# Latent attention: exponentials by query halves of a pair of key tiles, ScalarE's other tasks behind the second one, key turns at tiles 3 and 7

## The chip, the cores and the metric

The kernel runs on one core of a Trainium2 chip, as one program. The time is device microseconds of one execution; the number given for a kernel is the median of its runs. Profiles show one further execution of the same program, taken by the hardware profiler. TensorE does matmuls (it also loads their weights), VectorE and ScalarE do elementwise work, POOL (GpSimd) does elementwise work on on-chip memory, and SP issues DMAs. Each engine runs its own instructions in order and waits on semaphores.

## The reference, cut to what matters

The program is a two-layer decoder on 32 sequences of 56 tokens of width 256. Each layer has a self-attention, a cross-attention to 1500 context rows of width 64, and an expert layer. Only the cross-attention of the first layer is touched. In it every sequence attends, with 16 heads, to its own 1500 rows, which are rotated by position and serve as keys and as values:

```python
kv_rope = kv_c * cos[None] + _rotate_half(kv_c) * sin[None]
q_r = jnp.einsum('bshq,hqr->bhsr', q_big, W_qr)
k_r = jnp.einsum('bld,hdr->bhlr', kv_rope, W_kr)
scores = jnp.einsum('bhsr,bhlr->bhsl', q_r, k_r)
attn = jax.nn.softmax(scores, axis=-1)
ctx_c = jnp.einsum('bhsl,bld->bhsd', attn, kv_rope)
```

The kernel folds the weights of queries and keys into one matrix per head, so that scores are products of 64-wide queries with the rotated rows, and it leaves out the maximum in the softmax (another path takes over where sums go out of range; it isn't taken here).

## The kernel before

The function is latent_attention, the part between its two smaller blocks. It loops over B = 32 batches (sequences). The 1500 rows of a batch are KT = 12 key tiles of KP = 125 rows. The queries of a batch are 16 heads x 56 tokens = 896 columns, in two halves u = 0, 1 of 448 (8 heads each), each of which fills most of one accumulation bank. Queries and keys are split into a high and a low half-precision part.

For each pair of key tiles (six pairs in a batch) TensorE does, in this order: the score matmuls of the high queries (L1618, four of them: two tiles by two halves), those of the low queries (L1625, four that use half of the array's rows), then the value matmuls (L1585) of the pair before, which multiply the exponentials with the rows. The scores of a pair lie in banks 0 to 3. In the first pair the values are those of the last pair of the batch before, and behind them come that batch's denominators (L1595), ones times the sums of exponentials, into bank 7. At the tiles named in TURNS, behind the values, TensorE also transposes the next batch's keys (L1572, function turn): eight tiles into bank 6 at the first turn, four into bank 7 at the second. The second turn waits first for ct_made, the product of the batch before the present one:

```python
if c == 1 and past(b, 2):
    pe.wait_ge(ct_made, b - 1)
```

turn is called with the next batch, so in batch n this is the product of batch n - 1.

ScalarE takes the exponentials (L1699), one per key tile over both query halves, into one of NPB = 6 buffers. Between them it has tasks for the next batch: the high part of the keys (L1675, function high) behind tile 0, the value rows (L1681, function rows) behind tile 2, and the copies of the transposed keys (L1666, function evacuate) behind tiles 6 and 10.

VectorE adds the exponentials of the tiles up (L1759 for the first two tiles, then L1762 ten times; each raises summed). Between the sums of tiles 2 to 5 it does four steps for the batch before (function attended): the reciprocal of the denominators (L1735), two range tests (L1740, L1743), and the product of values and reciprocal (L1748), which raises ct_made.

POOL rotates the rows of the batch after the next as they land (L1527 to L1535) and makes the low part of the next batch's keys (L1541) once ScalarE has made the high part. SP issues the loads of rows and queries; those of queries wait for the last scores of a batch, and the rows' load stands behind them in the queue.

Semaphores carry the order: s_done (scores), exp_done (exponentials), pv_done (values), summed, den_done, ct_made, kl_made (low keys), kT_done and kT_made (turned keys, copied keys). There is no planner; the order of each engine is written out by hand in the loops below.

Of the kernel before, what the change touches and what calls it, by code (L numbers as in the profile page):

```python
# [8 lines left out]
ACT = mybir.ActivationFunctionType  # L9
# [6 lines left out]
B, T, D = 32, 56, 256  # L16
# [8 lines left out]
KT, KP = 12, 125  # L25
# [5 lines left out]
QSCALE = 64.0  # L31
# [54 lines left out]
def live(i, n=NT):  # L86

    return not isinstance(i, int) or 0 <= i < n
# [1226 lines left out]
def latent_attention(nc, k, t, weights):  # L1315


    with ExitStack() as ctx:
# [125 lines left out]
        with ExitStack() as main:  # L1444
# [38 lines left out]
                sem("denominators_done"), sem("ct_made"), sem("ones_made"), sem("dve"),  # L1483
                sem("good_reduced"), sem("good_counted"))

            TURNS = (5, 9)
            NTURN = len(TURNS)

            def past(i, least=0):
                return not isinstance(i, int) or i >= least  # L1490

            with nc.Block() as block:
# [54 lines left out]
                @block.tensor  # L1547
                def _(pe):
                    with pe.Fori(0, NG) as g:
                        for j in range(8):  # L1550

                            pe.wait_ge(ql_made, g * 16 + (1 + 2 * j))
                            for c in range(2):
                                ins = nc.tensor.matmul(
                                    ps[:, j % 4, 0:GN], A[:, c, 2 * j:2 * j + 2, :].rearrange(
                                        "p h d -> p (h d)"), cols[:, c, ds(g * GN, GN)],
                                    start=c == 0, stop=c == 1)
                            ins.then_inc(q_done, 1)

                    pe.wait_ge(ql_made, QALL)  # L1560
                    pe.wait_ge(ones_made, 1)

                    def turn(b, par, c):

                        pe.wait_ge(kl_made, b + 1)
                        if c == 1 and past(b, 2):

                            pe.wait_ge(ct_made, b - 1)
                        bank = ps[:, 6 + c, :].bitcast(F16)
                        for tt in range(8 * c, min(8 * c + 8, KT)):  # L1570
                            n = tt - 8 * c
                            ins = nc.tensor.transpose(  # L1572
                                bank[:, n * KS:n * KS + KP],
                                kk[:, par, tt].rearrange("p u d -> p (u d)"), id16[0:KP, 0:KP])
                        ins.then_inc(kT_done, 1)

                    def values(b, par, tt):
                        pe.wait_ge(exp_done, b * KT + (tt + 1))
                        if tt == 0:
                            pe.wait_ge(kv_made, b + 1)  # L1580
                        if tt == 0 and past(b, 2):

                            pe.wait_ge(ct_made, b - 1)
                        for u in range(2):
                            ins = nc.tensor.matmul(ps[u * DC:(u + 1) * DC, 4 + par, 0:8 * T],  # L1585
                                                   kv[:, par, tt, :], Pb[:, tt % NPB, u, :],
                                                   start=tt == 0, stop=tt == KT - 1)
                        ins.then_inc(pv_done, 1)

                    def denominators(b, par):  # L1590
                        pe.wait_ge(summed, (b + 1) * (KT - 1))

                        pe.wait_ge(kT_made, (b + 1) * NTURN)
                        for u in range(2):
                            ins = nc.tensor.matmul(ps[u * DC:(u + 1) * DC, 7, 0:8 * T], ones[:],  # L1595
                                                   dsum[:, par, u, :], start=True, stop=True)
                        ins.then_inc(den_done, 1)

                    def body(b, par):
                        if not live(b, B):  # L1600
                            for c in range(NTURN):
                                turn(b + 1, 0, c)
                            return
                        def queries(Q, u, rows=slice(0, P)):
                            return Q[rows, par, 8 * u:8 * u + 8, :].rearrange("p h t -> p (h t)")

                        for pair in range(KT // 2):
                            both = (2 * pair, 2 * pair + 1)
                            for tt in both:
                                if tt == 0:  # L1610

                                    pe.wait_ge(kT_made, (b + 1) * NTURN)
                                    pe.wait_ge(spread[par], 4 * half_count(b, par))
                                if past(b, 1) or tt >= 2:

                                    pe.wait_ge(exp_done, b * KT + (tt - 1))
                                for u in range(2):
                                    nc.tensor.matmul(ps[0:KP, 2 * (tt % 2) + u, 0:8 * T],  # L1618
                                                     kT[:, par, tt, 0:KP], queries(QH, u),
                                                     start=True, stop=False)  # L1620

                            for u in range(2):
                                for tt in both:
                                    rows = slice(0, DC) if tt % 2 == 0 else slice(DC, P)
                                    ins = nc.tensor.matmul(ps[0:KP, 2 * (tt % 2) + u, 0:8 * T],  # L1625
                                                           kT[rows, par, tt, 0:KP],
                                                           queries(QL, u, rows),
                                                           start=False, stop=True)
                                    if u == 1:
                                        ins.then_inc(s_done, 1)  # L1630
                            for tt in (2 * pair - 2, 2 * pair - 1):
                                if pair:
                                    values(b, par, tt)
                                elif past(b, 1):
                                    values(b - 1, (par + 1) % 2, KT + tt)
                            if pair == 0 and past(b, 1):
                                denominators(b - 1, (par + 1) % 2)
                            for tt in (2 * pair, 2 * pair + 1):
                                if tt in TURNS and live(b + 1, B):
                                    turn(b + 1, (par + 1) % 2, TURNS.index(tt))  # L1640

                    over_tiles(pe, body, 1, n=B)
                    values(B - 1, 1, KT - 2)
                    values(B - 1, 1, KT - 1)
                    denominators(B - 1, 1)

                    pe.wait_ge(reduced, 1)
                    nc.tensor.matmul(ps[0:1, 0, 0:1], all_good[0:KP, :], ones[:, 0:1], start=True,
                                     stop=True).then_inc(counted, 1)

                @block.scalar
                def _(act):
# [30 lines left out]
                    def body(b, par):  # L1683
                        if not live(b, B):
# [2 lines left out]
                            for c in range(NTURN):  # L1687
                                evacuate(b + 1, 0, c)
                            return
                        for tt in range(KT):  # L1690
                            act.wait_ge(s_done, b * KT + (tt + 1))

                            if tt >= NPB:
                                act.wait_ge(pv_done, b * KT + (tt - NPB + 1))
                                act.wait_ge(summed, b * (KT - 1) + max(tt - NPB, 1))
                            elif past(b, 1):
                                act.wait_ge(pv_done, b * KT + (tt - NPB + 1))
                                act.wait_ge(summed, b * (KT - 1) + (tt - NPB + 1))
                            nc.scalar.activation(Pb[:, tt % NPB, :, :],  # L1699
                                                 ps[0:KP, 2 * (tt % 2):2 * (tt % 2) + 2, 0:8 * T],  # L1700
                                                 ACT.Exp, scale=1.0 / QSCALE).then_inc(exp_done, 1)
                            if tt == 0 and live(b + 1, B):
                                high(b + 1, (par + 1) % 2)
                            if tt == 2 and live(b + 1, B):
                                rows(b + 1, (par + 1) % 2)
                            if tt - 1 in TURNS and live(b + 1, B):
                                evacuate(b + 1, (par + 1) % 2, TURNS.index(tt - 1))

                    over_tiles(act, body, 1, n=B)

# [1 line left out]
                def _(dve):  # L1712
# [38 lines left out]

                    def body(b, par):
                        for tt in range(1, KT):
                            dve.wait_ge(exp_done, b * KT + (tt + 1))
                            if tt == 1:
                                if past(b, 2):

# [880 lines left out]
```

## Time and profile before

| | us |
|---|---|
| median of 3 runs | 2271.59 |
| lowest and highest | 2271.37, 2271.95 |
| the profiled execution | 2272.24 |
| its span (first to last instruction) | 2270.5 |
| TensorE busy | 1639.4 (72%) |
| VectorE busy | 1619.5 (71%) |
| ScalarE busy | 1038.5 (46%) |
| POOL busy | 732.2 (32%) |

The page gives busy time by engine, then the costliest groups of instructions, by line, with the mean length of one and the idle time of the engine just before them. The batches of the latent attention run from about 490 to 1200 us of the span. Timelines give start and length of each instruction (runs of like ones merged, x4 is four), and in brackets how long the engine stood idle before it and what released it; "issue" is idle time for which the profile shows no wait. A granted clock of 1.00 is 2.4 GHz, 0.50 is 1.2 GHz.

### The profile page before, as it was taken

The page shows a single profiled execution, that of the slowest core. Times are in us where ns is not written, and L with a number is a line of the kernel's source. Part 1 is how long each engine was busy: PE and PEld are TensorE (multiplying, and loading weights), DVE is VectorE, ACT ScalarE, POOL GpSimd, SP SyncE. Part 2 cuts the span into 40 slices and gives each one's busy share as a digit, 9 for nine tenths or more (in the row PEclk, how much of TensorE's full clock was granted, in tenths as well). Part 3 has the DMA queues.
Part 4 walks back from the last instruction along what each step waited for, and adds up shares of the span by engine and source line. Part 5 has one row for each costly group of instructions (what it writes and reads, how often), then busy time and mean ns, then how long its engine had stood idle before and what let it go on. Part 6 is the DMA issues. An engine that isn't in the chain of part 4 may idle for free. (4 is left out here: it accounts for less than half of the span.)

```text
span 2270.5 us, 34114 instructions
## 1 busy us (share of the span) xinstructions
PE 1639.4 (72%) x10424; PEld 932.0 (41%) x10424; DVE 1619.5 (71%) x2595; ACT 1038.5 (46%) x1620; POOL 732.2 (32%) x587
## 2 busy tenths in 40 slices
PE   1444448779999999999997549736666477764993
PEld 0222226433333333333333348724444355543792
DVE  6988882558989889898881664468787556548574
ACT  0333331356566566566650334425555344435362
POOL 1211110023433434334310254524433334425342
PEclk9666665689999999999998679959899799986897
DMA  7800000011111111111100144520000100004234
GB/s 217 266 0 0 0 0 14 7 30 42 34 45 32 43 42 32 45 35 40 44 9 1 33 148 154 163 65 1 0 0 0 26 1 0 0 1 138 89 117 138
DMA packets 78308, 116.32 MB, mean 51 GB/s; under 512 B 11617, under 2 KB 59161, under 8 KB 77811
## 3 DMA queue, kind: packets, MB, share of 16 engines
q1 hardware_dynamic: 70451, 94.00, 14.7%
q0 software_dynamic: 7776, 21.28, 2.7%
q8 instruction: 46, 0.75, 0.1%
q14 instruction: 35, 0.29, 0.0%
HBM read 60.38 MB, written 40.19 MB: 44 GB/s over the span
## 5 line engine op out<-in xcount | busy, mean ns | idle before, releaser
L1699 ACT ACTIVATE lat_Pb<-banks 125x896 f32<-125x896 f32 x384 | 344.9, 916 | 275.4 <-PE banks L1625 264.6
L1762 DVE TENSOR_TENSOR lat_dsum<-lat_dsum,lat_Pb 125x896 f32<-125x896 f32 x320 | 413.0, 1291 | 26.3 <-ACT lat_Pb L1699 20.3
L1585 PE MATMUL banks<-lat_Pb,lat_kv 125*64 125x448 f32 x1536 | 331.7, 553 | 0.0
L1618 PE MATMUL banks<-lat_QH,lat_kT 128*125 128x448 f16 x768 | 204.8, 370 | 48.0 <-ACT lat_Pb L1699 42.6
L1541 POOL TENSOR_TENSOR lat_kk<-lat_rot,lat_kk 125x768 f16<-125x768 f32 x32 | 52.5, 1641 | 405.6 <-ACT lat_kk L1675 405.6
L1618 PEld LDWEIGHTS banks<-lat_QH,lat_kT 128*125 128x125 f16 x768 | 80.4, 136 | 191.0 <-ACT lat_Pb L1699 158.1
L1585 PEld LDWEIGHTS banks<-lat_Pb,lat_kv 125*64 125x64 f32 x1536 | 93.5, 136 | 153.9 <-issue 153.5
L2053 POOL DMA_INDIRECT sent_outputs<-moe_yb,moe_yidx x98 | 94.8, 968 | 118.3 <-ACT moe_yb L2294 103.1
L2189 PE MATMUL banks<-moe_w2d,moe_gT 88*128 (+3 forms) x780 | 102.4, 281 | 17.1 <-DVE moe_gT L2473 13.5
L1625 PE MATMUL banks<-lat_QL,lat_kT 64*125 64x448 f16 x768 | 114.6, 377 | 0.0
L1759 DVE TENSOR_TENSOR lat_dsum<-lat_Pb 125x896 f32<-125x896 f32 x32 | 60.7, 1898 | 74.5 <-ACT lat_Pb L1699 74.5
L1527 POOL TENSOR_TENSOR lat_rot<-lat_raw,lat_cosK 125x768 f32<-125x768 f32 x32 | 63.5, 1983 | 121.5 <-DMA lat_raw<-in_ctx_dram 121.1
L1735 DVE RECIPROCAL lat_rD<-banks 128x448 f32<-128x448 f32 x32 | 94.3, 2946 | 1.1 <-PE banks L1595 1.1
L2189 PEld LDWEIGHTS banks<-moe_w2d,moe_gT 88*128 88x128 f16 (+1 forms) x780 | 76.0, 101 | 32.5 <-issue 22.3
L2045 POOL DMA_INDIRECT sent_rows<-moe_arena,moe_idx x64 | 72.3, 1130 | 50.5 <-DVE moe_idx L2411 31.4
L622 ACT ACTIVATE causal_WTs<-banks 128x512 f32<-128x512 f32 x64 | 35.1, 595 | 102.0 <-PE banks L667 101.9
L2461 DVE COPY moe_xTb<-banks 128x1024 f16<-128x1024 f16 x49 | 33.9, 691 | 64.0 <-PE banks L2156 64.0
L2107 PE MATMUL banks<-moe_xTb,moe_w2i 128*88 128x256 f16 (+1 forms) x588 | 73.5, 275 | 0.0
L749 PE MATMUL banks<-bit_wq,bit_xT 128*128 128x512 f16 x32 | 19.2, 601 | 67.8 <-DVE bit_vf L895 67.2
L392 POOL TENSOR_TENSOR causal_Km<-causal_kT,hmask 128x896 f32<-128x896 f32 x16 | 38.9, 2429 | 80.8 <-ACT causal_qT L543 80.8
L2107 PEld LDWEIGHTS banks<-moe_xTb,moe_w2i 128*88 (+1 forms) x588 | 62.6, 112 | 4.2 <-issue 1.0
L1625 PEld LDWEIGHTS banks<-lat_QL,lat_kT 64*125 64x125 f16 x768 | 36.8, 132 | 64.3 <-issue 64.3
(410 smaller groups left out, 3728.9 us busy)
## 6 DMA issues: line engine op xcount, KB each, us to landing
moe_xb<-sent_rows SPq DMA_DIRECT2D x49, 257.0 KB, 2.9
lat_raw<-in_ctx_dram SPq DMA_DIRECT2D x32, 375.0 KB
moe_arena<-sent_outputs SPq DMA_DIRECT2D x16, 512.0 KB, 7.5
sent_rows<-zero SPq DMA_DIRECT2D x1, 7453.0 KB, 48.6
lat_QH<-lat_QT SPq DMA_DIRECT2D x64, 112.0 KB, 2.2
lat_QL<-lat_QT SPq DMA_DIRECT2D x64, 112.0 KB, 2.2
sent_rows<-zero SPq DMA_DIRECT2D x1, 5140.0 KB, 64.7
sent_outputs<-zero SPq DMA_DIRECT2D x1, 4096.0 KB, 38.5
```

Source lines behind the costliest of these rows:

```text
L1527: s(nc.gpsimd.tensor_tensor(rot[:, par], r, cosK[:], ALU.mult))
L1585: ins = nc.tensor.matmul(ps[u * DC:(u + 1) * DC, 4 + par, 0:8 * T], kv[:, par, tt, :], Pb[:, tt % NPB, u, :], start=tt == 0, stop=tt == KT ...
L1618: nc.tensor.matmul(ps[0:KP, 2 * (tt % 2) + u, 0:8 * T], kT[:, par, tt, 0:KP], queries(QH, u), start=True, stop=False)
L1625: ins = nc.tensor.matmul(ps[0:KP, 2 * (tt % 2) + u, 0:8 * T], kT[rows, par, tt, 0:KP], queries(QL, u, rows), start=False, stop=True)
L1699: nc.scalar.activation(Pb[:, tt % NPB, :, :], ps[0:KP, 2 * (tt % 2):2 * (tt % 2) + 2, 0:8 * T], ACT.Exp, scale=1.0 / QSCALE).then_inc(exp_ ...
L1735: s(nc.vector.reciprocal(rD[:], ps[:, 7, 0:8 * T]))
L1759: ins = nc.vector.tensor_tensor(dsum[:, par], Pb[:, 0], Pb[:, 1], ALU.add)
L1762: ins = nc.vector.tensor_tensor(dsum[:, par], dsum[:, par], Pb[:, tt % NPB], ALU.add)
L2045: nc.gpsimd.indirect_dma_start(xg[:, :], bass.IndirectOffsetOnAxis(ap=idx[:, c, i:i + 1], axis=0), rows[:, i, :], None).then_inc((sent0, s ...
L2053: nc.gpsimd.indirect_dma_start(ytok[:, :], bass.IndirectOffsetOnAxis(ap=yidx[:, n, h:h + 1], axis=0), yb[:, n % 3, h, :], None).then_inc(y ...
L2107: ins = nc.tensor.matmul(ps[0:FP, dst, j * BN:(j + 1) * BN], w[:, u, c, j * FP:(j + 1) * FP], rhs(v, c), start=a + c == 0, stop=a == 2 and ...
L2189: ins = nc.tensor.matmul(dst, gT2[:, n % 2, u, j, h * P:(h + 1) * P], w[:, v, j, :], start=a + j == 0, stop=last and not (gated and b < 0))
```

## The change

Three things change, in the loops of TensorE, ScalarE and VectorE.

The scores of a pair are made by query half: both tiles' high and low products for half 0, one increment of s_done, then the same for half 1. Half u of tile tt lies in bank 2u + tt mod 2. An exponential takes both tiles of a pair for one half, and writes two runs of 448 columns, one in each tile's buffer. Its waits for buffers go by pairs. TensorE's half u of a pair waits for the exponential of half u of the pair before.

ScalarE's tasks for the next batch stand behind the second exponential of a pair: high in pair 0, rows in pair 1, evacuate in the pair that follows a turn. TURNS goes from (5, 9) to (3, 7): the turns stand behind the values that are done in pairs 1 and 3, the copies behind pairs 2 and 4.

The value matmuls and VectorE's sums wait until both exponentials of their pair are done.

```diff
-            TURNS = (5, 9)
+            TURNS = (3, 7)
...
                     def values(b, par, tt):
-                        pe.wait_ge(exp_done, b * KT + (tt + 1))
+                        pe.wait_ge(exp_done, b * KT + (tt // 2 * 2 + 2))
...
-                                if past(b, 1) or tt >= 2:
-
-                                    pe.wait_ge(exp_done, b * KT + (tt - 1))
-                                for u in range(2):
-                                    nc.tensor.matmul(ps[0:KP, 2 * (tt % 2) + u, 0:8 * T],
+                                if past(b, 1) or pair:
+
+                                    pe.wait_ge(exp_done, b * KT + (2 * pair - 1 + u))
+                                for tt in both:
+                                    nc.tensor.matmul(ps[0:KP, 2 * u + tt % 2, 0:8 * T],
                                                      kT[:, par, tt, 0:KP], queries(QH, u),
                                                      start=True, stop=False)
...
-                                    if u == 1:
-                                        ins.then_inc(s_done, 1)
+                                ins.then_inc(s_done, 1)
...
+                        for pair in range(KT // 2):
+                            slot = 2 * pair % NPB
+                            for u in range(2):
+                                act.wait_ge(s_done, b * KT + (2 * pair + u + 1))
+                                if u == 0 and (past(b, 1) or 2 * pair >= NPB):
+                                    act.wait_ge(pv_done, b * KT + (2 * pair + 2 - NPB))
+                                    act.wait_ge(summed, b * (KT - 1) + (
+                                        max(2 * pair + 1 - NPB, 1) if 2 * pair >= NPB
+                                        else 2 * pair + 2 - NPB))
+                                nc.scalar.activation(Pb[:, slot:slot + 2, u, :],
+                                                     ps[0:KP, 2 * u:2 * u + 2, 0:8 * T],
+                                                     ACT.Exp, scale=1.0 / QSCALE).then_inc(exp_done, 1)
+                            if live(b + 1, B):
+                                if pair == 0:
+                                    high(b + 1, (par + 1) % 2)
+                                if pair == 1:
+                                    rows(b + 1, (par + 1) % 2)
+                                if 2 * pair - 1 in TURNS:
+                                    evacuate(b + 1, (par + 1) % 2, TURNS.index(2 * pair - 1))
...
                         for tt in range(1, KT):
-                            dve.wait_ge(exp_done, b * KT + (tt + 1))
+                            dve.wait_ge(exp_done, b * KT + (tt // 2 * 2 + 2))
```

## Rows read from the trace of the kernel before

**Rows 1.** The page's costliest groups, the latent exponentials.

```profile
L1699 ACT ACTIVATE lat_Pb<-banks 125x896 f32<-125x896 f32 x384 | 344.9, 916 | 275.4 <-PE banks L1625 264.6
```

**Rows 2.** Busy us by engine, a steady stretch; PEclk is TensorE's granted clock.

```profile
800.00:900.00 100.00, 94.33 (x512) 33.83 (x512) 87.55 (x68) 60.31 (x74) 36.85 (x23) 1.00 0.16 42
```

**Rows 3.** Timeline of one batch, TensorE and ScalarE: start us, length us, operation.

```profile
802.93 1.21 PE L1618 MATMUL banks<-lat_QH,lat_kT 128*125 128x448 f16 x4
...
806.15 0.92 PE L1595 MATMUL banks<-lat_dsum,lat_ones 125*64 125x448 f32 x4
...
807.00 0.97 PE L1618 MATMUL banks<-lat_QH,lat_kT 128*125 128x448 f16 x4
...
813.89 0.61 PE L1572 MATMUL banks<-id,lat_kk 125*128 125x125 f16 x8
...
814.34 0.92 PE L1618 MATMUL banks<-lat_QH,lat_kT 128*125 128x448 f16 x4
...
816.71 1.00 ACT L1666 ACTIVATE lat_kT<-banks 128x1000 f16<-128x1000 f16 x1
...
817.59 0.92 ACT L1699 ACTIVATE lat_Pb<-banks 125x896 f32<-125x896 f32 x1
...
818.57 0.59 PE L1618 MATMUL banks<-lat_QH,lat_kT 128*125 128x448 f16 x2 [0.61 <-ACT lat_Pb L1699]
...
819.61 0.20 PEld L1585 LDWEIGHTS banks<-lat_Pb,lat_kv 125*64 125x64 f32 x4 [0.33 <-issue]
...
821.27 0.39 PE L1572 MATMUL banks<-id,lat_kk 125*128 125x125 f16 x4
...
824.70 1.21 PE L1618 MATMUL banks<-lat_QH,lat_kT 128*125 128x448 f16 x4
```

**Rows 4.** Timeline of the same batch, VectorE and POOL; last row: next batch.

```profile
807.43 1.88 DVE L1759 TENSOR_TENSOR lat_dsum<-lat_Pb 125x896 f32<-125x896 f32 x1 [2.04 <-ACT lat_Pb L1699]
...
809.68 1.81 POOL L1527 TENSOR_TENSOR lat_rot<-lat_raw,lat_cosK 125x768 f32<-125x768 f32 x1 [1.32 <-DMA lat_raw<-in_ctx_dram]
...
809.73 2.71 DVE L1762 TENSOR_TENSOR lat_dsum<-lat_dsum,lat_Pb 125x896 f32<-125x896 f32 x1 [0.42 <-ACT lat_Pb L1699]
...
820.20 0.61 DVE L1748 TENSOR_TENSOR lat_QT<-banks,lat_rD 128x448 f32 x1
...
841.61 0.61 DVE L1748 TENSOR_TENSOR lat_QT<-banks,lat_rD 128x448 f32 x1
```

**Rows 5.** Timeline of the last batch, TensorE and VectorE.

```profile
1172.63 1.30 PE L1618 MATMUL banks<-lat_QH,lat_kT 128*125 128x448 f16 x4
...
1179.87 0.97 PE L1618 MATMUL banks<-lat_QH,lat_kT 128*125 128x448 f16 x4
...
1182.95 0.97 PE L1618 MATMUL banks<-lat_QH,lat_kT 128*125 128x448 f16 x4
...
1187.27 0.62 DVE L1748 TENSOR_TENSOR lat_QT<-banks,lat_rD 128x448 f32 x1
```

**Rows 6.** Timeline of TensorE after idle gaps, in later stages.

```profile
1335.80 1.47 PE L2189 MATMUL banks<-moe_w2d,moe_gT 88*128 88x256 f16 x12 [2.15 <-DVE moe_gT L2473]
...
1341.71 2.52 PE L2189 MATMUL banks<-moe_w2d,moe_gT 88*128 88x256 f16 x12 [3.14 <-DVE moe_gT L2473]
...
1602.93 0.66 PE L700 MATMUL banks<-id,rot_qk 128*128 128x128 f32 x4 [2.93 <-DVE rot_qk L949]
```

**Rows 7.** Busy us and granted clock just behind two of these gaps.

```profile
1342.00:1345.00 3.00, 3.00 (x16) 2.37 (x15) 2.31 (x6) 2.55 (x6) 2.39 (x3) 0.50 0.65 199
...
1605.00:1611.00 6.00, 5.42 (x21) 2.59 (x24) 4.03 (x6) 1.94 (x4) 5.18 (x4) 0.50 0.00 0
```

**Rows 8.** Timeline of the first batch, ScalarE, POOL and TensorE.

```profile
500.22 0.84 ACT L1675 ACTIVATE lat_kk<-lat_rot 125x768 f16<-125x768 f32 x1 [6.82 <-POOL lat_rot L1535]
...
501.21 1.64 POOL L1541 TENSOR_TENSOR lat_kk<-lat_rot,lat_kk 125x768 f16<-125x768 f32 x1 [1.02 <-ACT lat_kk L1675]
...
506.37 0.97 PE L1618 MATMUL banks<-lat_QH,lat_kT 128*125 128x448 f16 x4
```

More of the change, by code:

```diff
@@ L1608, in body @@
                             both = (2 * pair, 2 * pair + 1)
-                            for tt in both:
-                                if tt == 0:
+                            for u in range(2):
+                                if pair == 0 and u == 0:
                                     pe.wait_ge(kT_made, (b + 1) * NTURN)
                                     pe.wait_ge(spread[par], 4 * half_count(b, par))
-                                if past(b, 1) or tt >= 2:
-                                    pe.wait_ge(exp_done, b * KT + (tt - 1))
-                                for u in range(2):
-                                    nc.tensor.matmul(ps[0:KP, 2 * (tt % 2) + u, 0:8 * T],
+                                if past(b, 1) or pair:
+                                    pe.wait_ge(exp_done, b * KT + (2 * pair - 1 + u))
+                                for tt in both:
+                                    nc.tensor.matmul(ps[0:KP, 2 * u + tt % 2, 0:8 * T],
                                                      kT[:, par, tt, 0:KP], queries(QH, u),
                                                      start=True, stop=False)
-                            for u in range(2):
                                 for tt in both:
                                     rows = slice(0, DC) if tt % 2 == 0 else slice(DC, P)
-                                    ins = nc.tensor.matmul(ps[0:KP, 2 * (tt % 2) + u, 0:8 * T],
+                                    ins = nc.tensor.matmul(ps[0:KP, 2 * u + tt % 2, 0:8 * T],
                                                            kT[rows, par, tt, 0:KP],
@@ L1689, in body @@
                             return
[L1690 to L1707, printed above, removed]
@@ new lines, in body @@
+                        for pair in range(KT // 2):
+                            slot = 2 * pair % NPB
+                            for u in range(2):
+                                act.wait_ge(s_done, b * KT + (2 * pair + u + 1))
[14 more added lines that the diff above has]
+                                    evacuate(b + 1, (par + 1) % 2, TURNS.index(2 * pair - 1))
```

## The prediction

> **What bounds the kernel now.** I read the page's costliest groups first. The reader is to see there that the latent exponentials are a big item, that ScalarE stands idle ahead of them until TensorE's last score matmul [rows 1], and so that TensorE and ScalarE hand work to each other rather than one of them being full. The busy times of a steady stretch say the same: of 100 us TensorE is busy 94, VectorE 88, ScalarE 60, at full granted clock [rows 2]. TensorE is near its limit and VectorE close behind, so a change that takes a stall from TensorE has little room before VectorE is next.
>
> Then the timeline of one batch. I call the first score matmul of a batch S0, and that of its second pair of key tiles S1. S0 comes at 802.93 and the next one at 824.70 [rows 3]: a batch takes 21.77 us. Inside it the stall that the change is about is seen in the pair before 818.57: after the even tile's exponential come the key copy of L1666 at 816.71 and the odd tile's exponential at 817.59, and the odd tile's score matmuls start at 818.57 after 0.61 us of idle TensorE [rows 3]. ScalarE's other tasks stand between the two exponentials and TensorE waits for the second.
>
> Last I followed VectorE through the same batch, since the diff touches a wait of it. It does the first sum at 807.43, the second at 809.73, then the reciprocal for the batch before, three more sums with small operations between them, and at 820.20 the product L1748 that raises ct_made; the other six sums follow [rows 4]. The product goes by sums of the third pair of tiles, and TensorE is then at the end of the fifth: VectorE trails. ct_made comes at 820.81, 17.88 us after S0, and in the next batch at 842.22, 17.52 after its S0 [rows 3, 4]. Call it 17.7. In the kernel before, the second key turn (four transposes, L1572) reaches TensorE at 821.27 [rows 3], 0.46 us after that. This turn has a wait on ct_made for just that product, and passes it by half a microsecond.
>
> **The change part by part.**
>
> 1. Exponentials by query half, tasks behind the second. TensorE now gives ScalarE its first half of a pair after half of the score work, and needs it back a whole pair later. The last batch shows the pace without these stalls, since there ScalarE has no other tasks: pairs start at 1179.87 and 1182.95, 3.08 us apart [rows 5]. Per pair ScalarE then has two exponentials (2 x 0.916 us at most [rows 1]) and a task of up to 1.0, below 3.08, so it is off the path. The new output access (two runs of 448 instead of one of 896) does not occur before; the L1666 copies, which write in runs, take 1.00 us for 1000 elements, the exponentials 0.916 for 896 [rows 1, 3]. I bound a difference at 0 to 0.2 us per exponential and take 0; the slack of the pair covers it.
>
> 2. Two more changes per pair between full-height and half-height score matmuls on TensorE. No row shows this order. From below 0, since no matmul is dropped; from above 0.2 us a pair, since the eight transposes together, which are a change of kind too, take only 0.45 (813.89 to 814.34) [rows 3]. I take 0, being nearer the 3.08 that holds such changes already.
>
> 3. VectorE, and TensorE's value matmuls, wait for both exponentials of a pair. The values come one pair later, so nothing waits there. The second sum needs the second pair's exponentials. A pair's scores last about 1.4 us (3.08 less the 1.66 of values from 819.61 to 821.27 [rows 3]), so the first exponential starts 0.7 earlier, and the second ends 0.9 after the first: 0.17 later than the one that VectorE waits for now. Behind this wait stand reciprocal, sums and ct_made, which all move by 0.17.
>
> 4. The waits for buffers (pv_done, summed) by pairs. Half 0 of pair 3 needs the first sum, pair 4 three sums, pair 5 five; all come before ct_made, which TensorE waits for anyway (5). Cost 0; uncovered, one sum of 1.1 us a batch.
>
> 5. The turns at tiles 3 and 7. The first now stands in the second pair, behind POOL's low half of the keys (L1541), which starts 1.0 us after ScalarE's high copy does and takes 1.64 [rows 8]. With that copy behind the second exponential I get 0.7 of scores, some 0.3 to the exponential (an estimate), 1.8 of exponentials, 1.0 and 1.64: 5.4 us after S0, against an arrival of TensorE at 3.93 + 3.08 = 7.0. No wait; 1.6 us of cover. The second turn is another matter. S0 to S1 is a pair and the denominators, 3.08 + 0.85 (806.15 to 807.00 [rows 3]) = 3.93; three more pairs at 3.08 and the first turn's 0.45 bring TensorE to the second turn at S0 + 13.6. But ct_made is not there before S0 + 17.7: S1 to ct_made is 17.7 - 4.07 (802.93 to 807.00) = 13.63 now, and 3.93 + 13.63 + 0.17 = 17.73 after. VectorE's own sequence is unchanged. So TensorE, in order, stands 4.2 us at the turn, and queued behind it are the scores of pairs 4 and 5 and so the next batch.
>
> The new cycle goes through this wait: S0 to ct_made 17.73, 0.1 for the signal, 0.23 for four transposes (half of 0.45), two pairs 6.16, and the next S0 follows: 24.22 us in place of 21.77. It holds for batches 1 to 30, where a later batch's turn asks for ct_made: 30 x 2.45 = +73.5 us.
>
> 6. The clock. In this stretch it is full now [rows 2]. What a wait of 4 us does is seen elsewhere, with dense matmuls on both sides: after 2.15 us of idle TensorE at 1335.80 twelve matmuls take 1.47 us, after 3.14 us at 1341.71 the same twelve take 2.52, and the stretch from 1342 to 1345 has a granted clock of 0.50, that is 1.2 GHz, and after 2.93 us at 1602.93 it is 0.50 from 1605 to 1611 [rows 6, 7]. A wait of 4.2 us is longer than either, so I expect the low level after most of these waits, for 3 to 6 us in which TensorE does half of its work: 1.5 to 3 us lost, all on the cycle (pairs 4 and 5). Nearest in kind is the shorter one; I take 1.6 a batch: 30 x 1.6 = +48. The bounds are 0 and 3 (+90).
>
> 7. Batch 0. ScalarE waits there for POOL's rotation before its high copy; the third pair's scores start at 506.37. After the change the second pair's are done before that, but the first turn, now before the third pair, waits for POOL's L1541 (501.21 + 1.64 = 502.85) [rows 8]. The third pair then starts at about 503.3; some 3 us gained: -3.
>
> Sum: 73.5 + 48 - 3 = +118.5 on the profiled execution's 2272.24 (span 2270.5 and 1.7 around it) gives 2390.7; the median of the runs is 0.65 lower: 2390 us.
>
> A rule weighed against this: VectorE's sums stretch when POOL works. The second sum takes 2.71 us beside POOL's L1527 at 809.68 [rows 4], and the product comes 17.5 to 17.9 after S0; in the last batch, where POOL has nothing left, it ends at 1187.89, only 15.26 after S0 at 1172.63 [rows 5]. The Trainium skill (SBUF — State Buffer, section on the two separate sides) says that the port pair shared by the two is an exclusive lock: whoever starts first keeps it for its whole instruction. The trace agrees in that the sum ends about as long after POOL's operation as a sum alone takes. By that rule a slide of POOL's work against VectorE's could give back up to 2.4 us a batch; this is the second rival.
>
> **The rivals.**
>
> - The wait is there, the clock stays up. For it: it is full through 690 us of this stage now. Against: the 3.14 us gap [rows 6, 7]. Time: 2390 - 48 = 2342.
> - POOL's rotation falls clear of the sums. ct_made at S0 + 15.26 + 0.17, about 15.5; TensorE waits 2.0 us, no longer than the 2.15 that left the clock up; cycle 15.5 + 0.1 + 0.23 + 6.16 = 22.0: 30 x 0.2 - 3 = +3, 2275. For it: a slower TensorE ahead of S0 lets the raw rows land earlier against S0. Against: POOL starts on rows that land a fixed time after the batch's scores end, so at full clock it falls on the second sum as before.
> - Other side: the second turn does not wait, TensorE runs at the last batch's pace throughout. Cycle 3.93 + 5 x 3.08 + 0.45 + 0.23 = 20.0, which VectorE can just hold (busy 0.88 of 21.77 is 19.1 [rows 2]): 30 x -1.77 - 3 = -56, 2215. It decides as soon as ct_made comes before S0 + 13.6. For it: nothing in the trace of before shows TensorE waiting for that product. Against: it passes there by only 0.46 us, and 4.1 us would have to leave VectorE's sequence, which the change does not shorten.
>
> **How the numbers follow.** Forecast (wait and clock) 0.67; wait at full clock 0.20; POOL clear 0.08; no wait 0.05. The forecast's own range is 2355 to 2450: clock term 0.5 to 3 us a batch and item 2's cost up to 0.2 on the three pairs of the cycle. The range to 8 in 10 takes in the second case: 2325 to 2450. Within 0.2% is what a measurement of this kernel cannot tell from no change. Slower: 0.67 + 0.20 and half of the third, 0.91; same: a part of the third, 0.03; faster: the fourth and a rest of the third, 0.06.
>
> **What would show it.** The transposes L1572 in groups of four start after some 4 us of idle TensorE, released by VectorE's L1748, 30 times, about 120 us in all; TensorE's waits for the exponentials nearly vanish; a batch takes 25 to 26 us; the granted clock of the steady stretch falls below 1.00, to about 0.9; the turn starts right after ct_made. Wrong would be: a batch of 20 us, the product earlier than 14 us after S0, the turn released by something else, or waits of 4 us with the clock still at 1.00.

## The result and the profile after

The changed kernel takes 2408.19 us (median of 8 runs, 2402.56 to 2413.82), the kernel before 2271.77 in runs beside it: a ratio of 1.0601, 95% interval 1.0587 to 1.0615. It is slower by 136 us; 118 were forecast, in a range that holds the time. The profiled execution took 2400.5 us, 8 us less than the median; its span is 2398.8 us, where the kernel before had 2270.5.

First the page's groups, with the idle time of TensorE ahead of them at the end of the line: the score matmuls before, then in the changed kernel the score matmuls and the transposes of the key turns.

```profile
L1618 PE MATMUL banks<-lat_QH,lat_kT 128*125 128x448 f16 x768 | 204.8, 370 | 48.0 <-ACT lat_Pb L1699 42.6
```

```profile
L1618 PE MATMUL banks<-lat_QH,lat_kT 128*125 128x448 f16 x768 | 234.5, 388 | 1.7 <-DMA lat_QL<-lat_QT 1.7
...
L1572 PE MATMUL banks<-id,lat_kk 125*128 125x125 f16 x384 | 32.8, 224 | 107.9 <-DVE lat_QT L1746 97.8
```

No exponential holds the score matmuls any more (the 48.0 us before, among them the 0.61 of [rows 3], have become 1.7). In their place TensorE stands 97.8 us ahead of transposes, released by VectorE's product, now L1746: 30 waits, 29 of them 3.0 to 3.7 us long, and one of 1.0 in batch 30.

One batch of the changed kernel, in the timeline (start, length, operation):

```profile
802.40 0.59 PE L1618 MATMUL banks<-lat_QH,lat_kT 128*125 128x448 f16 x2
...
805.77 0.59 PE L1618 MATMUL banks<-lat_QH,lat_kT 128*125 128x448 f16 x2
...
809.88 0.59 PE L1618 MATMUL banks<-lat_QH,lat_kT 128*125 128x448 f16 x2
...
812.61 1.81 POOL L1527 TENSOR_TENSOR lat_rot<-lat_raw,lat_cosK 125x768 f32<-125x768 f32 x1 [1.29 <-DMA lat_raw<-in_ctx_dram]
...
812.87 2.50 DVE L1760 TENSOR_TENSOR lat_dsum<-lat_dsum,lat_Pb 125x896 f32<-125x896 f32 x1 [3.04 <-ACT lat_Pb L1696]
...
823.15 0.61 DVE L1746 TENSOR_TENSOR lat_QT<-banks,lat_rD 128x448 f32 x1
...
823.90 0.38 PE L1572 MATMUL banks<-id,lat_kk 125*128 125x125 f16 x4 [3.44 <-DVE lat_QT L1746]
...
826.43 2.66 PE L1585 MATMUL banks<-lat_Pb,lat_kv 125*64 125x448 f32 x8
```

S0 is at 805.77 and the pair before began at 802.40, so a pair takes 3.37 us. The second sum starts 7.10 us after S0 and meets POOL's L1527 as before [rows 4]. The product ends at 823.76, 17.99 after S0, and the turn starts 0.14 later; TensorE had stood there since S0 + 14.7. The values behind it take 2.66 us, where those ahead of it took 1.72: the clock. The next table has stretches ahead of this wait, two behind it, and one behind a wait after which the clock stayed up. Its columns are the stretch and its length, then busy us (and instructions) of TensorE's matmuls, its weight loads, VectorE, ScalarE and POOL, and last the granted clock, DMA share and GB/s:

```profile
799.00:802.00 3.00, 3.00 (x20) 1.17 (x18) 1.89 (x3) 1.92 (x3) 0.00 (x0) 1.00 0.00 0
...
825.00:828.00 3.00, 3.00 (x10) 0.94 (x12) 1.30 (x2) 2.31 (x3) 0.00 (x0) 0.50 0.00 0
829.00:832.00 3.00, 3.00 (x18) 1.13 (x16) 0.89 (x2) 1.73 (x2) 0.00 (x0) 1.00 0.00 0
...
851.00:870.00 19.00, 19.00 (x99) 6.73 (x98) 12.40 (x10) 11.91 (x15) 7.24 (x5) 1.00 0.17 44
```

From S0 to S0, 10 of the 29 batches 1 to 29 take 24.7 to 24.9 us, those whose wait leaves the clock up, and 19 take 26.2 to 27.8. Before, it was 21.77.

### The profile page after: what moved, and what is told of

Read it like the earlier page. It is cut to its first block and busy times, and to the rows that moved or that the text cites. A ratio compares the mean times of both kernels' runs of the same rounds, so it can differ in the third digit from the quotient of the medians.

```text
span 2398.8 us, 33607 instructions
## 1 busy us (share of the span) xinstructions
PE 1717.3 (72%) x10424; PEld 956.8 (40%) x10424; DVE 1591.1 (66%) x2595; ACT 1044.3 (44%) x1620; POOL 728.2 (30%) x587
## 5 line engine op out<-in xcount | busy, mean ns | idle before, releaser
L1696 ACT ACTIVATE lat_Pb<-banks 125x896 f32<-125x896 f32 x384 | 335.8, 916 | 398.2 <-PE banks L1623 367.6
L1585 PE MATMUL banks<-lat_Pb,lat_kv 125*64 125x448 f32 x1536 | 351.3, 581 | 0.0
L1618 PE MATMUL banks<-lat_QH,lat_kT 128*125 128x448 f16 x768 | 234.5, 388 | 1.7 <-DMA lat_QL<-lat_QT 1.7
L1541 POOL TENSOR_TENSOR lat_kk<-lat_rot,lat_kk 125x768 f16<-125x768 f32 x32 | 54.7, 1709 | 534.9 <-ACT lat_kk L1672 534.9
L1623 PE MATMUL banks<-lat_QL,lat_kT 64*125 64x448 f16 x768 | 162.0, 419 | 0.0
L1585 PEld LDWEIGHTS banks<-lat_Pb,lat_kv 125*64 125x64 f32 x1536 | 98.3, 143 | 142.2 <-issue 96.7
L1572 PE MATMUL banks<-id,lat_kk 125*128 125x125 f16 x384 | 32.8, 224 | 107.9 <-DVE lat_QT L1746 97.8
L1623 PEld LDWEIGHTS banks<-lat_QL,lat_kT 64*125 64x125 f16 x768 | 52.1, 132 | 134.9 <-issue 134.9
L1527 POOL TENSOR_TENSOR lat_rot<-lat_raw,lat_cosK 125x768 f32<-125x768 f32 x32 | 59.1, 1847 | 122.3 <-DMA lat_raw<-in_ctx_dram 122.0
L1572 PEld LDWEIGHTS banks<-id,lat_kk 125*128 125x128 f16 x384 | 22.5, 99 | 153.5 <-issue 146.6
L1757 DVE TENSOR_TENSOR lat_dsum<-lat_Pb 125x896 f32<-125x896 f32 x32 | 34.9, 1092 | 44.1 <-ACT lat_Pb L1696 44.1
```

The lines of the kernel that those rows point to most:

```text
L1527: s(nc.gpsimd.tensor_tensor(rot[:, par], r, cosK[:], ALU.mult))
L1572: ins = nc.tensor.transpose(bank[:, n * KS:n * KS + KP], kk[:, par, tt].rearrange("p u d -> p (u d)"), id16[0:KP, 0:KP])
L1618: nc.tensor.matmul(ps[0:KP, 2 * u + tt % 2, 0:8 * T], kT[:, par, tt, 0:KP], queries(QH, u), start=True, stop=False)
L1623: ins = nc.tensor.matmul(ps[0:KP, 2 * u + tt % 2, 0:8 * T], kT[rows, par, tt, 0:KP], queries(QL, u, rows), start=False, stop=True)
L1696: nc.scalar.activation(Pb[:, slot:slot + 2, u, :], ps[0:KP, 2 * u:2 * u + 2, 0:8 * T], ACT.Exp, scale=1.0 / QSCALE).then_inc(exp_done, 1)
```

## The experiments

**The early turns alone.** The kernel before, with one line changed.

```diff
-            TURNS = (5, 9)
+            TURNS = (3, 7)
```

> The kernel before with TURNS = (3, 7) and nothing else. Theory (the second turn waits for the product of the batch before): in the kernel before, TensorE reaches the second turn 18.3 us after S0; one pair of 3.6 us earlier is 14.7, while the product still comes at 17.7, so TensorE stands about 3 us there in 30 batches, a batch takes about 25 us, and with the clock falling after such waits the time is 2370 to 2420 us. Rival (the exponentials by halves make the loop slower, the early turn only shows it): 2262 to 2282 us, no wait of TensorE for L1748.

Measured: 2390.71 us, ratio to before 1.0521 (1.0504 to 1.0539). The waits of TensorE at L1572, by releaser (us, times), and one of the turns, in its trace:

```profile
  DVE lat_QT L1748: 85.0, 30
```

```profile
819.87 0.58 PE L1572 MATMUL banks<-id,lat_kk 125*128 125x125 f16 x4 [2.88 <-DVE lat_QT L1748]
```

The turns alone bring 118 us of loss, with the exponentials still one per tile. The wait belongs to the turn's place, as item 5 said.

**The halves alone.** The changed kernel with the turns back.

```diff
-            TURNS = (3, 7)
+            TURNS = (5, 9)
```

> The changed kernel with TURNS back at (5, 9). Theory (the second turn's wait, the clock after it, and 0.29 us more per pair for the order of the score matmuls): TensorE reaches the second turn at 3.37 + 0.85 + 4 x 3.37 + 0.45 = 18.15 us after S0, the product is there at 18.0, so no wait; a batch takes 6 x 3.37 + 0.85 + 0.68 = 21.75 us, the clock stays at 1.00, time 2262 to 2290 us (the upper end if the key copy behind the last exponential holds up the next batch's first scores). Rival (halves are slow in themselves): 2350 to 2410 us.

Measured: 2269.65 us, 0.9982 (0.9966 to 0.9997); a batch takes 21.5 to 21.8 us and the second turn passes without a wait:

```profile
817.69 0.39 PE L1572 MATMUL banks<-id,lat_kk 125*128 125x125 f16 x4
```

This is the other side of the same test: halves without the early turns are no slower than before, and hardly faster either.

**Another wait for the second turn.** What the turn overwrites is bank 7, whose last reader is the reciprocal. VectorE counts its small steps in a semaphore, own, three a batch, of which the reciprocal is the first; so its end can be waited for.

```diff
-                            pe.wait_ge(ct_made, b - 1)
+                            pe.wait_ge(own, b * 3 - 4)
```

> The changed kernel, whose second turn waits for the reciprocal of the batch before (the last reader of bank 7) and no longer for the product. Theory: the reciprocal ends 12.5 us after S0, TensorE comes at 14.6, so the wait is gone, and with it the low clock; a batch takes 6 x 3.37 + 0.85 + 0.68 = 21.75 us; time 2255 to 2285 us. Rival (VectorE is late and holds the loop at another place once this wait goes, at the buffers of the exponentials or the denominators): a batch takes 23 us or more, time over 2310 us.

Measured: 2267.46 us, 0.9979 (0.9966 to 0.9993); 21.54 us a batch at a clock of 1.00:

```profile
800.00:900.00 100.00, 100.00 (x522) 35.67 (x520) 82.92 (x67) 61.48 (x76) 40.44 (x25) 1.00 0.16 42
```

The whole loss is gone with turns at 3 and 7 in place, so VectorE's lateness matters only at that wait. The same edit in the kernel before:

> The kernel before with the second turn waiting for the reciprocal instead of the product. Theory: in the kernel before that wait passes 0.46 us early, so nothing changes: 2267 to 2277 us. Rival (the product's wait costs the kernel before something that its trace does not show): faster by 0.3% or more.

Measured: 2274.42 us, 1.0006 (0.9993 to 1.0019): no change, as the margin of 0.46 us said.

**The clock's share.** Work in place of idling, so that little but the clock differs:

```diff
+                            pe.wait_ge(own, b * 3 - 4)
+                            for n in range(16):
+                                nc.tensor.matmul(ps[0:KP, 7, 0:8 * T], kT[:, 1 - par, 0, 0:KP],
+                                                 QH[:, 1 - par, 0:8, :].rearrange("p h t -> p (h t)"),
+                                                 start=True, stop=True)
                             pe.wait_ge(ct_made, b - 1)
```

> The changed kernel with 16 extra matmuls (448 columns, into bank 7, overwritten by the turn) between the end of the reciprocal and the wait for the product, so that TensorE works through most of the wait of 3.3 us instead of standing idle. It measures the clock's share. Theory: the wait for the product stays the bound, the granted clock stays at 1.00 from 520 us to the end of the stage; in the trace of the changed kernel the low level costs about 1.7 us in some 22 of 30 batches, so the time is 30 to 55 us below the changed kernel's, 2350 to 2380 us. Rival (the low clock is hidden behind VectorE, or costs nothing): the time stays within 10 us of the changed kernel's or rises.

Measured: 2360.68 us, 1.0384 (1.0367 to 1.0402). Sixteen needless matmuls per batch make the changed kernel 47.5 us faster by the two medians, 48.8 with each set against the kernel before that ran beside it (136.4 and 87.7 us of loss). Its timeline at one turn and its steady stretch:

```profile
806.27 3.24 PE L1570 MATMUL banks<-lat_QH,lat_kT 128*125 128x448 f16 x16
809.47 0.40 PE L1577 MATMUL banks<-id,lat_kk 125*128 125x125 f16 x4
```

```profile
800.00:900.00 100.00, 99.82 (x519) 39.79 (x518) 73.62 (x62) 53.55 (x65) 33.16 (x22) 1.00 0.13 34
```

A batch takes 24.6 to 25.0 us there, the changed kernel's cycle at full clock. Between the two profiled executions the difference is 39 us (2400.5 and 2361.4): 19 batches with a fall, at 26.8 us in the mean where the others take 24.8. The medians are further apart; the profiled execution of the changed kernel has the highest mean granted clock of its runs, 0.853 where the others have 0.844 to 0.852.

**The order of the score matmuls.** On the kernel with the reciprocal's wait, both high halves first:

```diff
                                                      start=True, stop=False)
+                            for u in range(2):
                                 for tt in both:
                                     rows = slice(0, DC) if tt % 2 == 0 else slice(DC, P)
```

> The kernel with the reciprocal's wait, and the score matmuls of a pair in the order high half 0, high half 1, low half 0, low half 1 (each half still raises s_done by itself). Theory (the 0.29 us more per pair are two more changes between full-height and half-height matmuls): a pair takes 3.08 us again instead of 3.37, a batch 20.0 by TensorE, held at 20.0 to 20.6 by VectorE, whose own work is 19.1 us a batch; time 2220 to 2240 us, and TensorE starts to wait for sums at the denominators. Rival (the 0.29 us come from the finer handshake with ScalarE, two increments of s_done and two waits per pair): a pair stays at 3.37, time within 0.3% of the kernel with the reciprocal's wait (2267 us).

Measured: 2247.03 us, 0.9889 (0.9870 to 0.9909). Pairs are 3.08 us apart again (805.38 to 808.46), with the same two increments of s_done, so the 0.29 us are the order's and the rival falls. The time missed the expectation by 7 us, for TensorE and VectorE now wait for each other in turn:

```profile
805.38 0.97 PE L1618 MATMUL banks<-lat_QH,lat_kT 128*125 128x448 f16 x4
808.46 0.97 PE L1618 MATMUL banks<-lat_QH,lat_kT 128*125 128x448 f16 x4
...
812.58 0.97 PE L1595 MATMUL banks<-lat_dsum,lat_ones 125*64 125x448 f32 x4 [0.97 <-DVE lat_dsum L1761]
...
816.84 1.17 DVE L1761 TENSOR_TENSOR lat_dsum<-lat_dsum,lat_Pb 125x896 f32<-125x896 f32 x1 [3.32 <-ACT lat_Pb L1697]
```

The denominators wait for the last sum, the second pair's scores stand behind them, and VectorE then waits for those.

**The same order with the product's wait.** The changed kernel with that edit alone. This is the kernel that my sum described, with 3.08 us a pair.

> The changed kernel (turn waits for the product) with that order of the score matmuls. Theory: the product stays at about 17.7 us after S0, TensorE reaches the turn at 13.6 instead of 14.6 and waits 4.1 us instead of 3.3; two pairs of 3.08 behind it give a batch of 24.2 us at full clock. The longer wait lets the clock fall in nearly all batches, so time 2375 to 2400 us, 8 to 33 below the changed kernel. Rival (TensorE's order does not matter on this path, only VectorE's): within 5 us of the changed kernel's 2408.

Measured: 2423.96 us, 1.0669 (1.0640 to 1.0698). Missed: 16 us slower than the changed kernel, not 8 to 33 faster. TensorE comes earlier, waits longer, and the clock takes more back than the shorter pairs give:

```profile
806.30 0.58 PE L1572 MATMUL banks<-id,lat_kk 125*128 125x125 f16 x4 [4.47 <-DVE lat_QT L1747]
806.67 1.70 PE L1618 MATMUL banks<-lat_QH,lat_kT 128*125 128x448 f16 x4
...
812.43 0.97 PE L1618 MATMUL banks<-lat_QH,lat_kT 128*125 128x448 f16 x4
```

The pair from 806.67 to 812.43 takes 5.76 us, where the next ones take 3.08. The mean granted clock of the four stretches of 100 us from 600 to 1000 is 0.86 to 0.88, in the changed kernel 0.93 to 0.97. To take the clock out, the wait was filled here too (21 matmuls):

> The changed kernel with the high halves first and the turn waiting for the product (2424 us), and 21 extra matmuls between the reciprocal's end and the wait, as in the filled wait. It takes the clock out of the run that came out above its expectation. Theory (its cycle is 24.2 us as predicted, and the rest is the clock, which after waits of 4.3 to 4.8 us stays low for 6.8 us instead of 3.4): a batch takes 24.2 to 24.4 us at a clock of 1.00, time 2340 to 2355 us. Rival (something else in that order of matmuls is slow, the product or the pairs): above 2380 us.

Measured: 2349.07 us, 1.0352 (1.0330 to 1.0374); 24.0 to 24.7 us a batch, at a clock of 1.00:

```profile
800.00:900.00 100.00, 98.64 (x548) 44.00 (x547) 75.86 (x65) 52.79 (x64) 32.28 (x20) 1.00 0.13 34
```

So 75 us of the 2424 are the clock's. At full clock this order is 12 us faster than the other (2349 and 2361), and nothing else in it is slow.

**A faster version.** On the kernel with the reciprocal's wait and the high halves first, the denominators go to the second pair, ahead of its values:

```diff
+                            if pair == 1 and past(b, 1):
+                                denominators(b - 1, (par + 1) % 2)
                             for tt in (2 * pair - 2, 2 * pair - 1):
...
-                            if pair == 0 and past(b, 1):
-                                denominators(b - 1, (par + 1) % 2)
```

> The kernel with the reciprocal's wait and the high halves first, and the denominators of the batch before moved from the first pair to the second, between its score matmuls and its value matmuls. Theory: in the run without the move TensorE stands about 1 us at the denominators for VectorE's last sum, S1 comes at 4.6 to 5.1 instead of 3.8 us after S0, and VectorE then stands 3.3 us for the second pair's exponentials. With the move S1 comes at 3.1, the two no longer wait for each other in turn, and a batch takes 20.0 to 20.4 us instead of 20.8: time 2222 to 2238 us. Rival (VectorE with POOL beside it is full at 20.8 us a batch): less than 5 us below that run's 2247.

Measured: 2221.24 us, 0.9773 (0.9760 to 0.9786), 52 us below the kernel before that ran beside it. S1 comes 3.08 us after S0 (821.30 after 818.22), and a batch takes 20.0 to 20.2 us. Two rows of TensorE, and the steady stretch:

```profile
818.22 0.97 PE L1618 MATMUL banks<-lat_QH,lat_kT 128*125 128x448 f16 x4
821.30 0.97 PE L1618 MATMUL banks<-lat_QH,lat_kT 128*125 128x448 f16 x4
```

```profile
800.00:900.00 100.00, 98.94 (x560) 38.46 (x556) 99.01 (x75) 65.72 (x80) 43.22 (x25) 1.00 0.16 42
```

VectorE, the third engine of the row, is busy 99 of 100 us (87.55 before [rows 2]), and TensorE too. So the change, slower by 6% as it was made, is part of a kernel that is 2.3% faster once one wait, one order of matmuls and one place are mended. How much of the 52 us is due to the halves themselves is not shown: no run moves the denominators in the kernel before.

## Why the prediction was right

The step that decided was item 5 of the prediction: a wait that the kernel before passes by 0.46 us, with the turn moved ahead of it. Undoing the place, or the wait, each takes the whole loss away. Item by item:

- Item 1 held: TensorE's idle time ahead of the score matmuls fell from 48.0 us in the page of before to 1.7, and the exponentials' mean stayed at 916 ns with the new output access [rows 1].
- Item 2 was mis-sized: 0 taken, 0.2 bounded, 0.29 us a pair measured, a bound taken from transposes that are another kind of change. It lengthens the cycle by the two pairs behind the wait, and it made the wait 3.3 us instead of 4.2, as TensorE arrives a microsecond later. So TensorE stands 98 us ahead of the turns, where about 120 were named as the sign.
- Items 3 and 4 held: the product comes 17.6 to 18.2 us after S0, 17.73 forecast. Seven exponentials wait for VectorE's sums, 30.6 us of idle ScalarE in all, but most of that lies within TensorE's own wait, and no score matmul waits for an exponential.
- Item 5: the cycle at full clock is 24.7 to 24.9 us, 24.22 forecast, the difference being item 2's. Batch 30 was counted with the others, but takes 22.55: POOL has no rows left to rotate there, the product comes 15.50 us after S0, and the wait is 1.0 us. Without the clock the whole loss is 88 us (2360.7 less the 2273.0 beside it); 70.5 were forecast for it with batch 0.
- Item 6: 47.5 to 48.8 us against 48, but by luck, as the experiments show. The 48 were worked out for a wait of 4.2 us, and with waits of 4.2 to 4.9 the clock takes 75. I had read the loss per wait from gaps of about 3 us, and it happened to meet waits of about that length. Two errors, in items 2 and 6, nearly cancelled: with item 2 at 0, as taken, the time is 2424, not 2390.
- Item 7 failed: batch 0 takes 29.96 us instead of 30.22, a gain of 0.3 and not 3. TensorE's wait for POOL's L1541 stands there, 6.16 us long, and the third pair starts at 503.04 (503.3 forecast), 2.2 us earlier after S0 than before. What the item left out is the clock behind that wait: this pair runs at 0.55 and takes 5.33 us, where before the second pair bore the low clock and the third ran at 1.00 and took 3.53. The stretch of that pair in the changed kernel, then in the kernel before:

```profile
503.00:508.00 5.00, 5.00 (x19) 1.58 (x16) 3.59 (x3) 2.73 (x3) 4.76 (x4) 0.55 0.00 0
```

```profile
506.00:510.00 4.00, 4.00 (x29) 1.70 (x26) 3.27 (x3) 2.08 (x3) 3.84 (x3) 1.00 0.00 0
```

The misses sum to the distance from 2390 to 2408: 17 us at full clock (87.7 less 70.5), of which some 3 are item 7's and the rest, about 0.5 us in 30 batches, item 2's; and 1 us or less for the clock. Of the rivals, the wait at full clock is the filled run's 2361 rather than 2342, again by items 2 and 7; POOL falling clear is seen in batch 30 alone, in batches 1 to 29 its L1527 meets the second sum as before; the other side, no wait, is what the turns put back or the reciprocal's wait make of the kernel, and the price of 20.0 us a batch is what the last version reaches.

## What to carry to other kernels

A wait that costs nothing in a trace has a margin that the trace shows, and it is the first thing to look up when the waiting instruction moves ahead: here half a microsecond against a move of 3.6. Wait for the last reader of a buffer, not for a convenient later signal. Price a wait of TensorE by what its clock does behind it, and read that from the same loop if there is a trace of it: gaps of the same length elsewhere were not enough here.

## What was not expected of the hardware

Filling an idle wait with needless matmuls made a program 47.5 us faster, and 75 us where the waits were longer.

The length of a wait alone does not say whether the clock falls to 1.2 GHz. In the changed kernel's trace it fell in 19 of 29 batches, after waits of 3.0 to 3.7 us, and stayed up after ten of 3.1 to 3.3; a fall cost some 2.0 us (26.8 less 24.8). With the turns alone it fell in 28 of 29, after waits of 2.9 to 3.0 us, and a fall cost about 1.7 (25.9 less the 24.2 of the one batch without). With the high halves first and the product's wait it fell behind all 29 waits of 4.2 to 4.9 us, at 2.6 in the mean (26.9 less 24.3), and once more, in batch 30, behind one of 2.15, the length that the prediction had seen leave the clock up.

Two matmuls of full height and two of half height in turn, twice, took 0.29 us longer than four and four; why is not shown.
